# Branch number loaded first, and bulk loads held until four engines have begun their branch

**Profiler page.** How to read it: one execution, slowest core, us unless ns; L and a number is a source line. 1 busy time by engine, 2 the same in 40 slices (tenths; PEclk the granted TensorE clock), 3 DMA queues, 4 the chain that set the end, 5 groups by cost and what they waited for, 6 DMA issues and landing times.

```text
span 240.8 us, 3145 instructions; the slowest of 8 cores (235.5 to 240.8 us)
## 1 busy us (share of the span) xinstructions
PE 189.3 (79%) x1047; PEld 154.4 (64%) x1047; DVE 169.4 (70%) x306; ACT 141.2 (59%) x292; POOL 73.6 (31%) x50
## 2 busy tenths in 40 slices
PE   8499699494774489590957977799798998999990
PEld 7278577392453457350827646588486996999990
DVE  0225999879999999999898789642779517543300
ACT  2266587835358367734347685374769688588430
POOL 1134622006474647464274453506200000000000
PEclk9679859769598559856796598789999999689996
DMA  6992000000000000000000000000000000000001
GB/s 138 301 320 104 0 0 1 0 4 0 0 0 0 0 0 3 0 0 0 3 0 0 4 0 0 0 0 3 0 0 4 0 4 0 0 0 3 22 3 34
DMA packets 2118, 5.72 MB, mean 24 GB/s; under 512 B 370, under 2 KB 1010, under 8 KB 1970
## 3 DMA queue, kind: packets, MB, share of 16 engines
q1 hardware_dynamic: 1954, 5.44, 7.5%
q10 hardware_dynamic: 144, 0.03, 0.1%
HBM read 5.18 MB, written 0.29 MB: 23 GB/s over the span
## 4 chain that ended last, share of the span: by engine, by line
PE 32%; DVE 13%; ACT 5%; issue 3%; DVEq 0%; ACTq 0%
PE PS L1190 32%; DVE U L910 6%; ACT L570 2%; DVE one_role L1039 1%; DVE U L896 1%; DVE fa L993 1%; DVE one_role L1107 1%; DVE one_role L1115 0%; ACT one_role L744 0%; DVE fa L988 0%; ACT EP L705 0%; PE PS L1529 0%; ACT fa_t L705 0%; DVE fa_t L983 0%; DVE front L944 0%
## 5 line engine op out<-in xcount | busy, mean ns | idle before, releaser
L496 POOL TENSOR_TENSOR U<-U,cs 128x1024 f32<-128x1024 f32 x16 | 40.5, 2532 | 60.6 <-DVE carried L914 35.0
L570 ACT ACT_TABLE_LOAD x30 | 38.5, 1283 | 0.5
L665 ACT ACTIVATE A<-front,a_neg 128x256 f32<-128x256 f32 x64 | 27.1, 497 | 15.0 <-DVE U L910 14.8
L1190 PE MATMUL PS<-U,M 128*128 128x512 f32 x48 | 32.0, 790 | 2.7 <-POOL U L479 1.7
L910 DVE TENSOR_TENSOR_SCAN U<-A,U 128x256 f32<-128x256 f32 x32 | 33.5, 1104 | 0.0
L1190 PE MATMUL PS<-fa,WH 128*128 128x256 f32 x160 | 27.8, 324 | 3.3 <-DVE fa L977 3.3
L1190 PE MATMUL PS<-one_role_rounded,WH 128*128 128x64 f32 x160 | 23.1, 296 | 7.1 <-DVE one_role L983 4.1
L1190 PEld LDWEIGHTS PS<-one_role_rounded,WH 128*128 128x128 f32 x160 | 22.4, 216 | 8.3 <-DVE one_role L983 4.4
L1190 PEld LDWEIGHTS PS<-fa,WH 128*128 128x128 f32 x160 | 23.9, 221 | 5.4 <-DVE fa L977 4.1
L910 DVE TENSOR_TENSOR_SCAN U<-A,carried,U 128x256 f32<-128x256 f32 x32 | 26.7, 899 | 0.0
L1190 PE MATMUL PS<-front_rounded,pick 96*128 96x256 f32 x64 | 17.8, 392 | 6.8 <-DVE EP L939 3.6
(11 more groups left out here) (186 smaller groups left out, 323.3 us busy)
## 6 DMA issues: line engine op xcount, KB each, us to landing
U<-fmats SPq DMA_DIRECT2D x4, 640.0 KB, 12.7
M<-mats SPq DMA_DIRECT2D x1, 1064.0 KB, 8.9
WC<-taps SPq DMA_DIRECT2D x1, 512.0 KB, 5.5
x_extra<-extra SPq DMA_DIRECT2D x1, 256.0 KB, 2.8
x_own<-own SPq DMA_DIRECT2D x1, 256.0 KB, 5.9
outT<-EP SPq DMA_DIRECT2D x2, 128.0 KB, 1.8
w_in<-w_x SPq DMA_DIRECT2D x1, 128.0 KB, 4.7
t_rep<-rep SPq DMA_DIRECT2D x1, 128.0 KB, 14.5
```

The lines of the kernel that those rows point to most:

```text
L496: ended(pool.tensor_tensor(u, u, c, ALU.mult), h)
L570: act.preload_act_table_set({"ln": "natural_log_exp_and_others", "silu": "silu_and_others", "gelu": "gelu_and_others"}[name])
L665: ended(act.activation(A[:, (MIX[h].before + p) % NA, d, s, :], FRONT[FRONT_OF[h]].dl[:, d, :], ACT.Exp, scale=a_neg[:, d, n:n + 1]), h)
L1190: return te.matmul(out, w, x, start=start, stop=stop, **kw)
```

**Timings so far.**

| what | value |
|---|---|
| median of 3 runs | 241.89 us (241.69 to 261.31) |
| the profiled execution, span of the slowest core (core 0) | 240.8 us |
| spans of the even cores 0, 2, 4, 6 | 240.8, 239.7, 239.1, 240.3 us |
| spans of the odd cores 1, 3, 5, 7 | 237.0, 235.5, 237.3, 236.5 us |
| TensorE busy, core 0 | 189.3 us (79%) |
| VectorE busy, core 0 | 169.4 us (70%) |
| ScalarE busy, core 0 | 141.2 us (59%) |
| DMA, core 0 | 5.72 MB, nearly all of it in the first 21 us |

**Reference program.**

```
x = x + mamba(layernorm(x))       # W_in, 4-tap conv, silu, x_proj, dt, selective scan over 1024 steps, gate, W_out
x = x + ffn(layernorm(x))         # silu(x w1) * (x w2), gelu(. h1), gelu(. h2), w3; hidden 512, ternary weights
x = x + attention(layernorm(x))   # only the first 16 tokens attend, 16 heads of 8, up to 3 iterations
x = x + ffn(layernorm(x))
```

**Patch.** The load of the branch number becomes the first of SyncE's queue. SyncE then waits, after the load of w_in, until a semaphore reaches 4, and only then issues taps, own x, matrices, feed-forward weights and the rest. Each of the other four engines raises that semaphore by 1 as the first instruction of the side that it takes.

```diff
+        arrived = sem("arrived_in_role")
...
         @block.sync
         def _(sp):
+            sp.dma_start(role_sb[:, :], role).then_inc(role_in, 16)
             sp.dma_start(M[:, 0:P], mats[:, 0:P]).then_inc(ident_in, 16)
             sp.dma_start(x_extra[:, :], extra).then_inc(extra_in, 16)
-            sp.dma_start(role_sb[:, :], role).then_inc(role_in, 16)
             sp.dma_start(C[:, :], cols).then_inc(cols_in, 16)
             sp.dma_start(w_in[:, :], w_x).then_inc(wx_in, 16)
+            sp.wait_ge(arrived, 4)
             sp.dma_start(WC[:, :, :].rearrange("p k n -> p (k n)"), taps).then_inc(taps_in, 16)
             sp.dma_start(x_own[:, :], own).then_inc(own_in, 16)
             sp.dma_start(M[:, P:], mats[:, P:]).then_inc(mats_in, 16)
...
             te.wait_ge(role_in, 16)
             second = te.value_load(role_sb[0:1, 0:1])
             with te.If_eq(te.to_reg(second), 0):
+                te.sem_inc(arrived, 1)
                 program(ROLES[0])
             with te.Else():
+                te.sem_inc(arrived, 1)
                 program(ROLES[1])
```

More of the change, by code:

```diff
@@ L556, in _ @@
             with pool.If_eq(pool.to_reg(second), 0):
+                pool.sem_inc(arrived, 1)
                 run(FIRST["pool"].split(), units(ROLES[0]))
             with pool.Else():
+                pool.sem_inc(arrived, 1)
                 run(SECOND["pool"].split(), units(ROLES[1]))
@@ L766, in _ @@
             with act.If_eq(act.to_reg(second), 0):
+                act.sem_inc(arrived, 1)
                 run(FIRST["act"].split(), units(ROLES[0]))
@@ L1176, in _ @@
             with dve.If_eq(dve.to_reg(second), 0):
+                dve.sem_inc(arrived, 1)
                 run(FIRST["dve"].split(), units(ROLES[0]))
             with dve.Else():
+                dve.sem_inc(arrived, 1)
                 run(SECOND["dve"].split(), units(ROLES[1]))
```

**Outcome.** New time over old: 1.0191, so slower.

| | kernel before | changed kernel |
|---|---|---|
| first comparison, median of 5 executions each | 242.10 us | 247.75 us |
| ratio, 95% interval | | 1.0191 [1.0117, 1.0264] |
| measured again, 12 executions of the changed kernel | | 1.0037 [0.9997, 1.0078] |
| median over all comparisons of this study | 242.63 us (17 executions; 242.60 us with the three of the first comparison, whose core spans are not on record) | 243.86 us (12 executions) |
| median span of an even / an odd core in these | 239.65 / 235.85 us | 240.6 / 237.95 us |

The account below looks back on a forecast made before the run. The even cores were taken to set the end, their delayed loads passing through to it: 241.9 us plus 0.8 us gave 242.7 us, range 241.4 to 244.0 us, with 0.95 chance of staying within 2%.

Parts of the forecast that it names:

- The even cores set the end: Whole kernel: core 0 takes 240.8 us, core 1 237.0 us, none waits for another; odd gains alone don't count.
- TensorE is the last to report, so the loads leave at about 4.6 us: Even cores, start: TensorE begins its branch at 4.56 us, last of four; first held load at 4.6 instead of 2.87 us.
- At most 0.28 MB is missing, worth 0.8 us: Even cores' early loads: 0.54 MB stays ahead of the hold against 0.82 MB moved by 6 us; 0.8 us added.
- this delay is passed on to the end: Even cores' waits for own x (9.27 us) and weights (20.94 us): both chains pass the delay on, no later slack returns it fully.
- The odd cores gain 3 to 6 us: Odd cores' Else branch: code queued behind bulk loads comes first under the hold; 3 to 6 us gained, none counting.
- The neighbours' silence is worth little: First 6 us: neighbours' held loads free memory and DMA, even cores' weights land earlier, time 241.0 us; given little chance.
- No room for one core's clock: Whole kernel: the forecast's sum had no term for a single core running at a lower clock.

**Why the prediction missed its range though it had the direction.**

**The main cause.** The change holds the bulk loads back until four engines have begun their side of the branch. On the even cores that is 6.3 to 7.0 us (before: 2.9 us), because VectorE reports only after a copy of small columns that waits for the fourth load. The even cores, which end last, then get their feed-forward weights about 1.8 us later (mean start of the third cast 23.0 us in place of 21.2), and the time rises from 242.63 to 243.86 us over all executions compared. With that copy moved into the branch, and nothing else altered, the loads left at 3.7 to 4.1 us and the kernel took 240.61 us. With the load order of the change but no hold it took 242.48 us (two executions), like the kernel before, though a share of the order under 1 us isn't excluded.

That is the lasting part. The first comparison gave 247.75 us, outside the predicted 241.4 to 244.0 us; of its 5.65 us some 4.4 us did not come back, and in two of the three executions behind its ratio a single even core was long at a lower clock, told below. The median over all executions, 243.86 us, lies just inside that range, and that is luck: I had the loads leave 1.7 us later where they left 3.7 us later on average, and put at nothing the neighbours' wait, which gave a part of it back.

**The even cores set the end: right.** Median spans are 239.65 us (even) and 235.85 us (odd) before, and 240.6 and 237.95 us after.

**TensorE is the last to report, so the loads leave at about 4.6 us: wrong, and the step that failed first.** VectorE is the last. In core 0 its copy of the columns ends at 6.31 us and the first held load is issued at 6.85 us; on all twelve even cores traced, that load is issued 0.72 or 0.73 us after the copy starts. TensorE was read wrongly too: I took the start of its first matmul in the branch (4.56 us) for its report. In the kernel with the copy moved, the loads of core 4 left at 3.74 us, with that matmul still at 4.56 us, so TensorE's report ran ahead of matmuls that it had queued.

**At most 0.28 MB is missing, worth 0.8 us: mis-sized.** At the 300 GB/s that I gave, 0.28 MB are 0.9 us; the sum took 0.8 us without saying why. The larger fault is that I had counted the gap only up to 6 us. By 9 us core 0 had moved 0.93 MB in place of 1.79 MB; the 0.85 MB are 2.7 us at 320 GB/s, and its third weight cast started 3.3 us later (24.20 in place of 20.94 us), the mean of the even cores 1.8 us later. That this delay is passed on to the end was right in the main: the time rose by 1.2 us.

**The odd cores gain 3 to 6 us: wrong.** They lost 2.1 us. Their branch begins 5.4 us earlier on ScalarE (7.55 in place of 12.96 us in core 1), but their held loads wait until all four engines have begun the branch, 9.1 to 10.2 us, and own x is used at 16.17 us in place of 15.69 us. With the order alone, without the hold, the branch began at 7.11 us, own x was used at 10.74 us, and the odd median fell to 232.7 us. The reading that the branch code came late because of the bulk loads is borne out, but holding them was not needed: in core 1 the first packet that carries instructions started at 10.61 us before, at 4.17 us with the hold and at 3.87 us with only the number loaded first. What held that packet up in the kernel before, while the bulk loads ran, no trace shows. The Trainium skill, "Runtime: NRT & Kernel Launch", section on instruction fetch mechanics, says that a taken branch whose target isn't already at hand has to fetch it by DMA before it can run; this trace agrees, with those packets in core 1 and none in core 0 in the first 20 us, and with 8.7 to 8.9 us of idle time by "issue" on TensorE and VectorE of core 1 of the kernel before.

**The neighbours' silence is worth little: wrong.** I had set that rival aside because the core's own DMA engines were 88% busy from 3 to 6 us. A busy share near 1 did not mean full speed: with the copy moved, core 4 moved 321 GB/s from 6 to 9 us at a share of 1.00 when its neighbour was loading (265 GB/s), and 387 GB/s at 1.02 when its neighbour was held (11 GB/s). With the copy moved and the neighbours held, the kernel took 240.61 us; with the same early issue but the neighbours loading too, 242.99 us. So the neighbours' wait was worth about 2 us there (1.9 by the ratios to the kernel before, 2.4 by the medians). It lets the even cores of the changed kernel load alone too, which hides a part of what the late issue costs: from 9 to 12 us its core 4 moved 412 GB/s and its neighbour 14 GB/s. How large that part is, no run shows. The Trainium skill, "HBM Reference", section on specifications, says that the two cores of a pair share one stack's bandwidth, about 358 GB/s each when both stream and about 425 GB/s for one alone; the 240 to 332 GB/s of the cores of the kernel before from 6 to 12 us, all of them loading, and the up to 428 GB/s of an even core of the changed kernel, beside one that moved 22 GB/s, agree in kind, the former below the page's share.

**No room for one core's clock: a term left out.** The first comparison gave 247.75 us, 3.9 us above the median over all executions compared. In two of its executions a single even core was 3.9 and 5.1 us longer than the median even core of that execution, at a lower mean clock: 245.3 us at 0.826 and 246.0 us at 0.820, where the median even core had 0.844 and 0.848. I have no trace of those two. That such a core belongs to the change is not borne out: measured again, the ratio was 1.0037 [0.9997, 1.0078], and the kernel before has executions like that as well (245.38 us with core 2 at 243.6 us and a clock of 0.811). What starts the drop stays open.

**What to carry to other kernels.**

Before a load is held behind a report, follow each reporting engine's queue back to what it waits for; one small operation that itself needs a load of the same queue can hold everything (243.86 us against 240.61 us with it moved). A load that unlocks a branch belongs first in the queue, and that alone brought the far branch forward by 5.9 us (12.96 to 7.11 us). Where two cores share memory and only one of them sets the end, letting that one load first can be worth more than the wait costs the other (240.61 against 242.99 us); here the other had 3.8 us to spare (235.85 against 239.65 us).

**What the runs showed of the hardware that I had not expected.**

The DMA share of a core doesn't tell its speed: it read 1.00 at 321 GB/s while the neighbouring core moved 265 GB/s, and 1.02 at 387 GB/s while that core moved 11 GB/s, both in core 4 from 6 to 9 us.

The far side of a branch can be paid for in the load order: core 1's first packet of instructions started at 10.61 us with the branch number third in the queue and at 3.87 us with it first.

The granted clock can part two cores that do the same work. Windows of cores 0 and 2 of the changed kernel in the last feed-forward stage, from one execution:

```profile
core 0: us, PE busy (x) PEld busy (x) DVE busy (x) ACT busy (x) POOL busy (x), PEclk, DMA share, GB/s
210.00:220.00 10.00, 9.34 (x71) 8.74 (x70) 6.50 (x30) 8.22 (x14) 0.00 (x0) 0.94 0.01 2
220.00:230.00 10.00, 10.00 (x74) 9.79 (x73) 2.75 (x9) 6.45 (x20) 0.00 (x0) 0.89 0.04 13
...
core 2: us, PE busy (x) PEld busy (x) DVE busy (x) ACT busy (x) POOL busy (x), PEclk, DMA share, GB/s
210.00:220.00 10.00, 9.73 (x70) 9.42 (x69) 5.70 (x23) 7.48 (x14) 0.00 (x0) 0.83 0.00 0
220.00:230.00 10.00, 9.78 (x47) 9.28 (x48) 3.62 (x18) 6.55 (x17) 0.00 (x0) 0.60 0.01 2
230.00:240.00 10.00, 10.00 (x47) 9.82 (x46) 1.09 (x5) 1.88 (x6) 0.00 (x0) 0.50 0.04 13
240.00:250.00 10.00, 10.00 (x43) 9.55 (x43) 0.00 (x0) 1.99 (x6) 0.00 (x0) 0.50 0.01 3
```

Core 2 does 70 matmuls in the first of these windows and 47 in each of the next two, and stays at half clock (0.50, the 1.2 GHz level) from 222 us until nearly 253 us although TensorE is busy throughout. Core 0 falls to 0.50 too, from about 219 to 222 us, but comes back to 1.00. Both were busy over 9.3 of the 10 us from 210 to 220 us, so idle time doesn't explain why only one of them stayed low.
